# Expert ids taken out by fp16 matmuls, later similarities moved behind them, and one matmul a token for the first batch

### What does this kernel compute?

```python
q = jnp.einsum('bnd,de->bne', x, w_q)
...
sim = jnp.einsum('pbnhd,hkpd->pbnhk', q, keys)
sx, ix = jax.lax.top_k(sim[0], TOPK)
sy, iy = jax.lax.top_k(sim[1], TOPK)
all_scores = (sx[..., :, None] + sy[..., None, :]).reshape(b, n, H, TOPK * TOPK)
all_indices = (ix[..., :, None] * NUM_KEYS + iy[..., None, :]).reshape(b, n, H, TOPK * TOPK)
scores, pk = jax.lax.top_k(all_scores, TOPK)
indices = jnp.take_along_axis(all_indices, pk, axis=-1)
wd = down_embed[indices]
wu = up_embed[indices]
h = jnp.einsum('bnd,bnhkd->bnhk', x, wd)
h = gelu_new(h)
h = jax.nn.softmax(scores, axis=-1) * h
out = jnp.einsum('bnhk,bnhkd->bnd', h, wu)
```

### What was edited?

- The one-hots of the places are made in two tiles, because pick number k of a sorted list can only be at some of the 20 places: 8 places for all picks (512 columns), 12 places for half of them (384 columns), 896 in place of 1280. The candidates' ids are stored in the matching order.
- The halvings and the reduction are gone: for each half batch, 20 fp16 matmuls (`pick`) with the identity as the moving operand add the products up in PSUM, already turned. Two of the three transposes go with them.
- The split in high and low part is done after that on the turned ids: two ScalarE activations (scale and shift, then rounding by a large constant) and two VectorE instructions. GpSimd's and VectorE's `number` are gone.
- `place` compares the low part with a grid of 0 to 127; the tile of shifted ids that `groups` made for it (`elS`) is gone.
- The first batch's `token` uses one matmul a token, as the others do, with `half` on ScalarE and the added half in `weigh`.
- Blocks of the expert product and similarities of the later batches (`block`, `like`) move behind the first batch's `pick` and `onehots` on TensorE and ScalarE, and three of the filling matmuls (`warm`) are dropped. `weigh` of the first two batches waits for 8 of the 16 blocks.
- One square root on ScalarE moves ahead of a copy; a grid and an fp16 identity are made by GpSimd.

```diff
 ORDER = {
     "pe": """
-onehots0.0 token0.0 ... token0.7 mix0.0 onehots1.0 warm0.0 warm0.1
-turn_20.0 warm0.2 query0.0 warm0.3 ...
+pick0.0 block0.11 pick0.1 onehots0.0 block0.12 like0.4 like0.5 block0.13 block0.14 block0.15 token0.0 ... token0.7 mix0.0 pick1.0 pick1.1 onehots1.0 like0.6 like0.7
+turn_20.0 query0.0 warm0.3 ...
...
     "act": """
-onehots0.0 soft1.0 soft1.1 onehots1.0 ...
+soft0.0 soft0.1 block0.9 block0.10 block0.11 onehots0.0 block0.12 like0.4 like0.5 block0.13 block0.14 block0.15
+half0.0 ... half0.7 soft1.0 soft1.1 onehots1.0 like0.6 like0.7 ...
...
-        SUMMED = (0,)
+        SUMMED = ()
...
             def weight(b, q):
...
-                link(v.tensor_tensor(hot[:, :, :].rearrange("p c (j t) -> p c j t", t=TC),
-                                     pkf[:, q, :].rearrange("p (j t) -> p j t", t=TC).unsqueeze(1).broadcast_to([P, CAND, 4, TC]),
-                                     iox[:, :, :].unsqueeze(2).broadcast_to([P, CAND, 4, TC]), ALU.is_equal))
-                h4 = hot[:, :, :].rearrange("p c (k h) -> p c k h", h=PH)
-                link(v.tensor_tensor(h4, h4, candi[:, q, :, :].unsqueeze(2).broadcast_to([P, CAND, 8, PH]), ALU.mult))
-                for k in (10, 5):
-                    link(v.tensor_tensor(hot[:, 0:k, :], hot[:, 0:k, :], hot[:, k:2 * k, :], ALU.add))
-                v.tensor_reduce(eid[:, b % 2, q, :], hot[:, 0:5, :].rearrange("p c j -> p j c"), AX,
-                                ALU.add).then_inc(sem("hot_used"), 1)
+                v.tensor_tensor(hotA[:, q, :, :].rearrange("p c (j t) -> p c j t", t=TC), pA.unsqueeze(1).broadcast_to([P, 8, 4, TC]),
+                                ioc[:, 0:8, :].unsqueeze(2).broadcast_to([P, 8, 4, TC]), ALU.is_equal)
+                link(v.tensor_tensor(hotB[:, q, :, :].rearrange("p c (j t) -> p c j t", t=TC), pB.unsqueeze(1).broadcast_to([P, 12, 2, TC]),
+                                     ioc[:, 8:20, :].unsqueeze(2).broadcast_to([P, 12, 2, TC]), ALU.is_equal))
+                hA, hB = (w[:, q, :, :].rearrange("p c (k h) -> p c k h", h=PH) for w in (hotA, hotB))
+                v.tensor_tensor(hA, hA, ci[:, 0:8, :].unsqueeze(2).broadcast_to([P, 8, 8, PH]), ALU.mult)
+                v.tensor_tensor(hB, hB, ci[:, 8:20, :].unsqueeze(2).broadcast_to([P, 12, 4, PH]), ALU.mult).then_inc(sem("hot_used"), 1)
...
             def groups(b, _):
...
+                link(v.tensor_scalar(elT[:, 1, :], eh[:, 1, :], ROUND, None, ALU.subtract))
+                v.scalar_tensor_tensor(elT[:, 0, :], elT[:, 1, :], -float(P), ps[:, 3, 0:P], ALU.mult, ALU.add).then_inc(sem("elT_ready"), 1)
...
-                link(v.tensor_tensor(elS[:, :, :], elT[:, 0, :].unsqueeze(1).broadcast_to([P, EH, P]),
-                                     ld["io16"][:, :].unsqueeze(2).broadcast_to([P, EH, P]), ALU.subtract))
...
             def place(b, c):
...
-                v.tensor_tensor(X[:, c % 2, :, :].rearrange("p (c e) t -> p c e t", c=EH),
-                                elS[:, :, c * TC:c * TC + TC].unsqueeze(2).broadcast_to([P, EH, 16, TC]),
-                                iox[:, 0:16, :].unsqueeze(1).broadcast_to([P, EH, 16, TC]), ALU.is_equal)\
+                v.tensor_tensor(X[:, c % 2, :, :], elT[:, 0, c * TC:c * TC + TC].unsqueeze(1).broadcast_to([P, P, TC]),
+                                grid[:, :, :], ALU.is_equal)\
                     .then_inc(sem("X_ready"), 1)
...
             def weigh(b, c):
...
-                if m == 0:
-                    v.wait_ge(sem("G_ready"), 2 * EH)
+                if c == 0:
+                    v.wait_ge(sem("G_ready"), EH if b < 2 else 2 * EH)
...
             def onehots(b, _):
                 act.wait_ge(sem("eT_psum"), b + 1)
-                copy(elT[:, :, :].rearrange("p a c -> p (a c)"), ps[:, 3, 0:256], "elT_ready")
...
+                act.activation(eh[:, 0, :], ps[:, 3, 0:P], ACT.Identity, bias=half64[:, 0:1], scale=1.0 / P).then_inc(sem("e0_ready"), 1)
                 copy(whl[:, 0, :], ps[:, 3, 256:384], "whi_ready", WSCALE)
...
+                act.activation(eh[:, 1, :], eh[:, 0, :], ACT.Identity, bias=half64[:, 1:2]).then_inc(sem("e1_ready"), 1)
...
+            def pick(b, q):
+
+                pe.wait_ge(sem("hot_used"), 2 * b + q + 1)
...
+                for c in range(7):
+                    mm(ps[64 * q:64 * q + 64, 3, 0:P], hotA[:, q, c, :], id16[:, :], c == 0, False)
+                for c in range(12):
+                    mm(ps[64 * q + 32:64 * q + 64, 3, 0:P], hotB[:, q, c, :], id16[:, :], False, False)
+                i = mm(ps[64 * q:64 * q + 64, 3, 0:P], hotA[:, q, 7, :], id16[:, :], False, True)
+                i.then_inc(sem("pick_used"), 1)
+
             def onehots(b, _):
-                pe.wait_ge(sem("elh_ready"), b + 1)
                 pe.wait_ge(sem("wts_ready"), 2 * b + 2)
...
-                pe.transpose(ps[:, 3, 0:128], elh[:, 0, :], ident[:, :])
-                pe.transpose(ps[:, 3, 128:256], elh[:, 1, :], ident[:, :])
                 pe.transpose(ps[:, 3, 256:384], wts[:, b % 2, :, :].rearrange("p a c -> p (a c)"),
                              ident[:, :]).then_inc(sem("eT_psum"), 1)
```

More of the change, by code:

```diff
@@ L230, in program @@
         rs = sb("rs", [P, 4, NT])
-        over(HDb, [P, NT * P])
-        xcT = over(HDb, [P, NT * P])
+        xcT = ctxTb[:, :]
         cov = over(Ghigh, [P, D + 1])
@@ L246, in program @@
         candi = sb("candi", [P, 2, CAND, PH], F16)
-        sc = sb("sc", [P, 2, PH, 8])
+        sc, ex_ = (Xb[:, k:k + 128].rearrange("p (a h k) -> p a h k", a=2, h=PH) for k in (3328, 3456))
         pk = sb("pk", [P, 2, PH, 8], U32)
         pkf = sb("pkf", [P, 2, PH * 8], F16)
-        hot = sb("hot", [P, CAND, PH * 8], F16)
+        hot = sb("hot", [P, 2, 896], F16)
+        hotA = hot[:, :, 0:512].rearrange("p q (c j) -> p q c j", c=8)
+        hotB = hot[:, :, 512:896].rearrange("p q (c j) -> p q c j", c=12)
+        id16, half64 = sb("id16", [P, P], F16), sb("half64", [P, 2])
+        ioc = sb("ioc", [P, CAND, TC], F16)
         dd = sb("dd", [P, 2, PH, 8])
         zz = sb("zz", [P, 2, PH])
-        ex_ = sb("ex_", [P, 2, PH, 8])
         wts = sb("wts", [P, 2, 2, 64])
         eid = sb("eid", [P, 2, 2, 64])
-        eidi = sb("eidi", [P, 3, P], I32)
         ld["rows"] = hot[:, :, :].rearrange("p c j -> p (c j)").bitcast(F32)[0:1, 0:512]
         rr = eid[:, 1, 0, :]
-        elh = sb("elh", [P, 2, P])
+        eh = Xb[:, 3072:3328].rearrange("p (a t) -> p a t", a=2)
         elT = sb("elT", [P, 2, P], F16)
         whl = sb("whl", [P, 2, P], F16)
-        iox = sb("iox", [P, CAND, TC], F16)
-        elS = ld["downT"][:, 0:512].bitcast(F16).rearrange("p (e t) -> p e t", e=EH)
+        grid = sb("grid", [P, P, TC], F16)
         X = Xb[:, 0:P * TC].bitcast(F16).rearrange("p (b e t) -> p b e t", b=2, e=P)
@@ L306, in program @@
         CW = [(0, 3, 5), (3, 3, 6), (6, 2, 7), (8, 3, 4), (11, 3, 5), (14, 2, 6)]
+        SIM_BANK = [0, 1, 2, 3, 0, 1, 0, 1]
         G_ORDER = [0, 2, 4, 6, 8, 10, 12, 14, 1, 3, 5, 7, 9, 11, 13, 15]
@@ L356, in _ @@
                         sp.wait_ge(sem("G_psum"), 2 * EH)
+                        sp.wait_ge(sem("sim_psum"), NT)
                     src = a[n]
@@ L374, in _ @@
             g.memset(dc[:, :, :], 0.0).then_inc(sem("dc_clear"), 1)
-            g.iota(iox[:, :, :], pattern=[[1, CAND], [0, TC]], base=0, channel_multiplier=0,
-                   allow_small_or_imprecise_dtypes=True).then_inc(sem("iox_ready"), 1)
+            for at, base, step, k in ((0, 0, 1, 4), (4, 8, 1, 2), (6, 12, 2, 2), (8, 4, 1, 4), (12, 10, 1, 2), (14, 13, 2, 2), (16, 16, 1, 4)):
+                g.iota(ioc[:, at:at + k, :], pattern=[[step, k], [0, TC]], base=base, channel_multiplier=0,
+                       allow_small_or_imprecise_dtypes=True)
+            g.memset(half64[:, 0:1], -(0.5 - 0.5 / P))
+            g.memset(half64[:, 1:2], ROUND).then_inc(sem("iox_ready"), 1)
             g.memset(V[:, :, :], 1.0)
@@ L420, in _ @@
             g.tensor_scalar(A0, A0, 3.1415925, -3.1415925, ALU.min, ALU.max).then_inc(sem("ang_ready"), 1)
+            g.iota(grid[:, :, :], pattern=[[1, P], [0, TC]], base=0, channel_multiplier=0,
+                   allow_small_or_imprecise_dtypes=True).then_inc(sem("grid_set"), 1)
             g.wait_ge(sem("wc_ready"), 1)
@@ L443, in look_a @@
                 ci = candi[:, q, :, :].rearrange("p c h -> p h c")
[L444 to L448, removed]
+                c2 = ci[:, :, 0:16].rearrange("p h (s f) -> p h s f", s=2)
+                g.tensor_tensor(c2[:, :, :, 0:4], yi.rearrange("p h (s f) -> p h s f", s=2),
+                                xi[:, :, 0:1].unsqueeze(3).broadcast_to([P, PH, 2, 4]), ALU.add)
+                g.tensor_tensor(c2[:, :, :, 4:6], yi[:, :, 0:4].rearrange("p h (s f) -> p h s f", s=2),
+                                xi[:, :, 1:2].unsqueeze(3).broadcast_to([P, PH, 2, 2]), ALU.add)
```

(76 more changed lines are left out.)

42 lines of the change are left out of this document (21 added, 21 removed).

### What does the profiler show before the change?

How to read it: one execution, slowest core, us unless ns; L and a number is a source line. 1 busy time by engine, 2 the same in 40 slices (tenths; PEclk the granted TensorE clock), 3 DMA queues, 4 the chain that set the end, 5 groups by cost and what they waited for, 6 DMA issues and landing times.

```text
span 416.7 us, 8318 instructions
## 1 busy us (share of the span) xinstructions
PE 365.2 (88%) x2964; PEld 295.7 (71%) x2964; DVE 318.2 (76%) x1231; ACT 202.8 (49%) x405; POOL 118.5 (28%) x248
## 2 busy tenths in 40 slices
PE   8989989928767687776999996998999999999996
PEld 6977765528666464554787796886788887687996
DVE  6899779889999999987899889789415772253554
ACT  3554356620002105535767454664883599826521
POOL 4610202005346004463440669342133400020000
PEclk9999999975568868996999999999999999999999
DMA  7970000040000000000000000000000000000000
GB/s 233 349 291 0 2 1 2 0 177 2 2 1 2 0 2 2 1 2 0 2 3 2 0 2 0 2 15 2 0 2 2 2 13 3 2 0 2 14 0 13
DMA packets 6149, 11.92 MB, mean 29 GB/s; under 512 B 2013, under 2 KB 4573, under 8 KB 5598
## 3 DMA queue, kind: packets, MB, share of 16 engines
q1 hardware_dynamic: 6110, 11.42, 7.8%
HBM read 10.89 MB, written 0.52 MB: 27 GB/s over the span
## 4 chain that ended last, share of the span: by engine, by line
PE 47%; DVE 14%; POOL 4%; issue 2%; ACT 2%; DVEq 0%
PE ps L1272 44%; DVE mx L1178 3%; DVE Xb L1113 3%; PE ps L1550 1%; POOL Sb L491 1%; PE ps L1607 1%; ACT probs L718 1%; DVE tix L996 1%; DVE HDb L1137 1%; POOL rs L499 1%; DVE Y L1105 1%; PE ps L1629 0%; DVE xnb L1238 0%; POOL rs L498 0%; DVE Xb L1134 0%
## 5 line engine op out<-in xcount | busy, mean ns | idle before, releaser
L1272 PE MATMUL ps<-dnb,Sb 128*128 128x128 f32 x448 | 56.1, 278 | 4.6 <-POOL Sb L491 3.1
L1272 PEld LDWEIGHTS ps<-dnb,Sb 128*128 128x128 f32 x448 | 53.3, 192 | 9.0 <-POOL Sb L491 3.8
L1272 PEld LDWEIGHTS ps<-Y,Xb 128*128 128x128 f16 x640 | 44.3, 166 | 19.6 <-DVE Xb L1113 11.5
L1272 PE MATMUL ps<-Y,Xb 128*128 128x32 f16 (+1 forms) x640 | 47.0, 240 | 12.8 <-DVE Xb L1113 9.6
L625 ACT ACT_TABLE_LOAD x37 | 47.5, 1283 | 0.7
L529 ACT ACTIVATE Sb<-ps 128x256 f32<-128x256 f32 (+2 forms) x54 | 26.5, 493 | 40.6 <-PE ps L1272 22.3
L761 ACT ACTIVATE Sb<-ps 128x256 f32<-128x256 f32 x84 | 31.1, 380 | 28.8 <-PE ps L1272 28.7
L1272 PE MATMUL ps<-ctxTb,sb_guT 128*128 128x256 f32 x168 | 44.1, 399 | 0.6 <-ACT ctxTb L529 0.6
L1178 DVE TENSOR_REDUCE mx<-ps 128x8 f32<-128x2048 f32 x16 | 36.6, 2290 | 7.7 <-PE ps L1272 7.6
L1113 DVE TENSOR_TENSOR Xb<-sb_downT,iox 128x2048 f16<-128x2048 f16 x32 | 40.3, 1280 | 0.9 <-PE ps L1272 0.7
L1272 PE MATMUL ps<-Xb,sb_guT 128*128 128x256 f32 x168 | 40.9, 383 | 0.0
(11 more groups left out here) (296 smaller groups left out, 679.9 us busy)
## 6 DMA issues: line engine op xcount, KB each, us to landing
sb_guT<-in_guT SPq DMA_DIRECT2D x1, 2688.0 KB
dnb<-in_dn SPq DMA_DIRECT2D x1, 1792.0 KB
simb<-in_w_q SPq DMA_DIRECT2D x1, 1024.0 KB, 5.7
simb<-in_w_qT SPq DMA_DIRECT2D x1, 1024.0 KB, 7.3
Gb<-in_dft SPq DMA_DIRECT2D x2, 256.0 KB, 3.2
Gb<-in_ctx SPq DMA_DIRECT2D x1, 512.0 KB, 3.8
sb_x<-in_x SPq DMA_DIRECT2D x1, 512.0 KB, 5.0
sb_downT<-in_downT SPq DMA_DIRECT2D x1, 512.0 KB, 8.7
```

The costliest lines, as they stand in the source:

```text
L1272: return pe.matmul(o, l, r, start=start, stop=stop)
```

### How long did it take before?

| what | value |
|---|---|
| time, median of 3 runs | 422.16 us (417.86 to 423.82) |
| time of the profiled execution | 418.86 us |
| its span in the profile | 416.7 us |
| TensorE busy | 365.2 us (88%) |
| VectorE busy | 318.2 us (76%) |
| ScalarE busy | 202.8 us (49%) |
| GpSimd busy | 118.5 us (28%) |
| largest shares of the chain that ended last | PE 47%, DVE 14%, POOL 4%, issue 2%, ACT 2% |

### What did the forecast say?

VectorE was taken as the limit from the first lookup to the second half of the run, then TensorE. The terms 6 - 3 + 3 + 3, about 9 us, plus 1 to 2 from smaller waits, gave 412 us, range 405.5 to 418.

### Faster or slower?

Run time went down by 0.73%.

The changed kernel takes 415.96 us (median of 20 runs, 413.30 to 421.15) against 419.69 us of the kernel before (20 runs, 417.45 to 429.50). The ratio is 0.9927 with a 95% interval of 0.9903 to 0.9951, so it is faster by some 2 to 4 us, within 2%, where 412 us and about 10 us less were forecast.

A forecast was written before the change was run, and what follows sets the result against it.

The forecast's parts named there:

- The first lookup, 6 us: First batch's lookup: starts some 6 us earlier, with less VectorE work and exponentials no longer behind the blocks.
- The first batch's adds, 3 us off: First batch's tokens: the eight `weigh` each gain an add of 0.41 us, less overlap about 3 us lost.
- The second batch, "about 3 stay": Second batch's lookup: a saving of 4.3 us, capped because `mix` with its 6.71 us then ends last; about 3 stay.
- The third batch, "perhaps 3": Third batch's lookup: perhaps 3 us gained, as attention waits lie beside it.
- its rival: Picks and two ScalarE steps lengthen the chain to `groups`; VectorE's freed time becomes waits, TensorE's additions stay: 423 us.
- The fourth batch, zero: Fourth batch, TensorE the limit: GpSimd's `number` leaves a chain, 40 `pick` matmuls (about 2.5 us) come in; counted zero.
- Smaller waits, 1 to 2 us: Unplaced further gain of 1 to 2 us from smaller waits, on top of the sum of about 9 us.

### Why was the prediction wrong?

The main cause of the small gain: the change did take the work off VectorE and started the first tokens some 7 us earlier, but it paid for this with new work at two places where the paying engine sets the time, and part of the rest of what it removed was not on the path. With the first batch's two matmuls a token put back alone, the kernel took 410.97 us instead of 415.96, and the stretch of the first batch's tokens 22.52 us instead of 26.42; with 36 of 40 id matmuls left out in the third and fourth batch it took 413.15 us, and the stretch of the fourth batch's lookup 13.7 us instead of 16.2. The intervals of these times (as ratios to the kernel before 0.9738 to 0.9933, 0.9831 to 0.9925, and 0.9903 to 0.9951 for the changed kernel) overlap; the stretches carry the reading.

The prediction added 6 us for the first lookup, took 3 off for the first batch's adds, added 3 each for the second and third batch, nothing for the fourth, and 1 to 2 for smaller waits. By the profiles it was 6.8 - 3.9 + 0.6 + 2.0 - 1.5 = 4.0 us, and 0.6 us more in the profiled executions from a higher granted clock of TensorE near 30 us, ahead of the changed work (1.00 against 0.56; 1.00 is its level of 2.4 GHz, 0.50 that of 1.2 GHz). The largest single miss is the second batch's.

- **The first lookup, 6 us.** Right in kind, and a little more: 6.8 us. The new order with the old id work started the tables 2.3 us earlier, as the exponentials no longer stand behind the blocks; the other 4.5 us are the halvings, the reduction, the shifted ids and the integer split that VectorE no longer does. The prediction also counted 0.15 us each for a shorter compare and a shorter product of them, 0.3 us a half batch, and this was not there: with fewer columns but twice the instructions they take 1.67 us together, as before (1.68).
- **The first batch's adds, 3 us off.** Right in kind, too small: 3.9 us. Each of the eight token groups has two fp32 instructions of 256 columns instead of one, and the prediction took off an overlap that wasn't there. VectorE is busy for 26.07 of 26.42 us in this stretch. The dropped matmuls saved 7.1 us of TensorE, which waited for VectorE in any case.
- **The second batch, "about 3 stay".** This step failed: 0.6 us stayed. At the residual add behind the first batch's product with the up-embeddings (`mix`) the lead was 6.1 us, 2.6 more than at the product, as forecast; but at the first batch's rotation, with which VectorE starts on the attention that follows, it was 4.1. The prediction stopped at the product. Behind it, TensorE's list has the 40 id matmuls of the second batch (2.79 us) and the last two key similarities of a later batch, which the change moved there (3.46 us), and ScalarE copies these before it normalises the first batch, at 122.93 us although the factors were there at 119.35 us. VectorE stood idle for 1.9 us before the rotation. With the similarities moved into the first batch's tokens, the stretch from residual add to rotation shrank from 10.9 to 9.6 us, and, with the two matmuls a token back as well, from 11.8 to 9.6. In the second case the tokens grew by 3.7 us, so the time was no better than with the two matmuls alone; in the first they did not grow in the one trace, and the time (415.29 us) can't be told from the changed kernel's.
- **The third batch, "perhaps 3".** Too high: 2.0 us between the first rotation and the third batch's product. It did not come the way that was forecast. The work that VectorE no longer does in the weight stages has little part in it: with 7.1 us of idle VectorE work put back in the third and fourth batch, the stretch from the first rotation to the end grew by 0.9 us. Up to the third batch's tables 2.1 us were lost: VectorE stands idle for 2.94 us behind the id matmuls and the two ScalarE steps, which the prediction had named as its rival. Behind the tables 4.1 us were won: during that idle time GpSimd's eight small steps of a norm took 2.7 us in place of 5.2, TensorE did not wait 2.76 us for the normalised rows, and its next eight matmuls took 1.97 us at a granted clock of 1.00 in place of 3.75 us at 0.50. That the one follows from the other is read from the traces; no run tested it alone. With 36 of the 40 id matmuls left out the tables came 2.5 us earlier, the norm took 3.9 us, TensorE waited 1.45 us and the eight matmuls took 3.75 us again, and nothing was gained at the product.
- **The fourth batch, zero.** This failed too: it cost 1.5 us. From the third batch's product to the third rotation, where this lookup lies, it takes 16.2 us in place of 14.7. The id matmuls were sized well (2.81 us against an estimate of 2.5), but GpSimd's number work, which left the chain there, did not make up for them, as the prediction assumed: with 36 of the 40 left out the stretch took 13.7 us, so that without them it is 1.0 us shorter than before, and they cost 2.5. TensorE is busy for 94.13 of 98 us in this stage.
- **Smaller waits, 1 to 2 us.** None was seen.

The time itself, 415.96 us, lies within the stated 405.5 to 418 us, and there luck has a part: the forecast counted down from 422.16 us, the median of three runs of the kernel before, and 20 runs of it have 419.69. Of the saving of about 10 us that was forecast 3 to 4 are there.

The id matmuls, 40 of 128 columns at a granted clock of 1.00 (2.4 GHz), take 2.81 us or 70 ns each. The Trainium skill ("TensorE: Matmul & The Clock Gate", section "Back-to-back issue gap") gives about 81 ns for a sustained pair of weight load and matmul at this width; here, with weights of only 64 or 32 columns, they are somewhat faster.

What stays open is whether the two similarities, moved into the first batch's tokens beside one matmul a token, shorten the kernel, and how much of the 2.0 us lost around the first rotation is theirs and how much the id matmuls': only the similarities were moved.

### What carries over to other kernels?

When work moves from a full engine to another, ask at each place of use which of them is the full one there: a kernel with several stages has several answers, and a step that pays in the first stage can cost in the last. Halving the matmuls of an engine that waits gained nothing here, as the other side of the trade was one more instruction a group on the engine it waits for. And follow a lead to the next point where the engines meet: what was put behind the shortened work, in the same in-order list, now ends last.

### What was not expected of the hardware?

The same small GpSimd instruction can take ten times as long in another place: in the kernel before, a conversion of 128 x 64 values ahead of the candidates' ids took 0.23 us at 67 us and 2.29 us at 95 us, with VectorE busy both times, the second time with fp16 instructions of 2048 columns. The eight small steps of a norm took 2.7 us while VectorE stood idle, and 5.2 us in the kernel before, beside VectorE's fp16 instructions of 1024 columns; TensorE waited for their result there. So it seems that work of VectorE cost time here by way of a third engine. No experiment was made on it.
